# A mixture-of-experts layer: expert 8 also loaded before the routing is known, and the routing tables built on two engines

**Trace summary.** One profiled execution on the slowest core, in us unless ns is written; L12 is line 12 of the kernel. 1 busy time (PEld: TensorE's weight loads), 2 busy tenths in 40 slices (PEclk: granted clock), 3 DMA queues, 4 the chain that ended last, 5 costly groups with the idle time before them and its releaser, 6 DMA issues.

```text
span 1794.9 us, 26032 instructions; the slowest of 8 cores (1748.6 to 1794.9 us)
## 1 busy us (share of the span) xinstructions
PE 1583.1 (88%) x8602; PEld 747.1 (42%) x8602; DVE 681.8 (38%) x1099; ACT 453.4 (25%) x666; POOL 591.6 (33%) x645
## 2 busy tenths in 40 slices
PE   5979979787999687999989987699998899986999
PEld 3434434333444233444433433344443444442444
DVE  5642212211222117777655676322221222221365
ACT  2312212221223112333365411122222222221100
POOL 3232424332445213433350012233323334443231
PEclk9989989988999698999999999899999999998999
DMA  9955695999698976554261459356989969399697
GB/s 251 190 106 107 146 186 131 195 197 208 142 191 176 203 195 197 150 179 142 71 142 41 141 170 212 63 109 122 190 184 187 192 144 211 92 191 216 209 326 276
DMA packets 100528, 304.38 MB, mean 170 GB/s; under 512 B 39335, under 2 KB 39335, under 8 KB 86576
## 3 DMA queue, kind: packets, MB, share of 16 engines
q0 software_dynamic: 65552, 184.73, 55.0%
q1 hardware_dynamic: 34848, 117.98, 18.6%
HBM read 777.07 MB, written 82.84 MB: 479 GB/s over the span
## 4 chain that ended last, share of the span: by engine, by line
PE 68%; DMA 21%; DVE 4%; issue 3%; another core or an unknown queue 2%; ACT 1%; POOL 1%; DVEq 0%; SPq 0%; ACTq 0%; POOLq 0%
DMA xg<-xn_d,tok 16%; PE pb L444 11%; PE pb L350 10%; PE pb L345 9%; PE pb L395 7%; PE pb L373 7%; PE pb L379 6%; PE pb L457 3%; PE pb L468 3%; PE pb L562 3%; PE pb L507 3%; DMA wup<-WuA,idx 2%; PE pb L361 2%; PE pb L303 1%
## 5 line engine op out<-in xcount | busy, mean ns | idle before, releaser
L350 PE MATMUL pb<-xnT,ss 128*128 128x512 bf16 x1024 | 245.4, 383 | 13.5 <-DVE hsh L769 13.5
L345 PE MATMUL pb<-xnT,ss 128*128 128x512 bf16 x1024 | 246.0, 384 | 1.6 <-ACT ssg L641 1.6
L1209 POOL DMA_INDIRECT wdn<-WdA,idx x94 | 92.9, 989 | 457.8 <-PE pb L395 434.4
L444 PE MATMUL pb<-wsd,hsh 128*128 128x512 bf16 x1024 | 223.5, 379 | 0.0
L373 PE MATMUL pb<-wgt,xgT 128*128 128x512 bf16 x752 | 191.5, 401 | 33.2 <-DMA wgt<-WgA,idx 24.3
L769 DVE TENSOR_TENSOR hsh<-ssg,pb 128x512 bf16<-128x512 bf16 x128 | 88.0, 687 | 343.8 <-PE pb L350 272.8
L379 PE MATMUL pb<-wup,xgT 128*128 128x512 bf16 x752 | 187.8, 395 | 33.3 <-DMA wup<-WuA,idx 33.3
L974 DVE TENSOR_TENSOR ht<-sg,pb 128x512 bf16<-128x512 bf16 x94 | 64.6, 688 | 345.1 <-PE pb L379 257.5
L395 PE MATMUL pb<-wdn,hT 128*128 128x512 bf16 x752 | 190.5, 399 | 2.7 <-DVE hT L984 2.7
L641 ACT ACTIVATE ssg<-pb 128x512 bf16<-128x512 f32 x128 | 76.5, 597 | 448.6 <-PE pb L345 314.5
L350 PEld LDWEIGHTS pb<-xnT,ss 128*128 128x128 bf16 x1024 | 100.5, 99 | 138.1 <-issue 21.3
(11 more groups left out here) (204 smaller groups left out, 1704.1 us busy)
## 6 DMA issues: line engine op xcount, KB each, us to landing
y_d<-ysb SPq DMA_DIRECT2D x94, 512.0 KB
xin<-x_in SPq DMA_DIRECT2D x32, 512.0 KB, 12.7
ss<-Ss_d POOLq DMA_DIRECT2D x32, 512.0 KB
xn_d<-xn_tok SPq DMA_DIRECT2D x32, 256.0 KB, 10.6
wsd<-Wsd_d POOLq DMA_DIRECT2D x8, 1024.0 KB
x_d<-xin SPq DMA_DIRECT2D x16, 512.0 KB, 5.6
x1r<-x_d SPq DMA_DIRECT2D x16, 512.0 KB, 5.8
x_d<-x1r SPq DMA_DIRECT2D x16, 512.0 KB, 3.5
```

The costliest lines, as they stand in the source:

```text
L345: m = e.matmul(pb[6][:, :], ss[j % 4][:, ch(kc)], xnT[:, kc, t * 512:(t + 1) * 512], start=(kc == 0), stop=(kc == KC - 1))
L350: m = e.matmul(pb[7][:, :], ss[j % 4][:, ch(8 + kc)], xnT[:, kc, t * 512:(t + 1) * 512], start=(kc == 0), stop=(kc == KC - 1))
L444: m = e.matmul(pb[b + n][:, :], hsh[:, hc, ch(c)], wsd[:, hc * 1024 + n * 512:hc * 1024 + n * 512 + 512], start=(hc == 0), stop=(hc == 15))
L1209: e.indirect_dma_start(out=dst[:, :], out_offset=None, in_=table[:, :], in_offset=bass.IndirectOffsetOnAxis(ap=idx[:, b:b + 1], axis=0), b ...
```

**Timings so far.**

- time, median of 3 runs (lowest, highest): 1876.54 us (1786.85, 1963.81)
- the profiled execution, its own time: 1796.44 us
- its span on the slowest core (core 7); the others: 1794.9 us; 1748.6 to 1785.7 us
- busy on core 7: TensorE, VectorE, GpSimd, ScalarE: 1583.1, 681.8, 591.6, 453.4 us
- moved by DMA, mean rate: 304.38 MB, 170 GB/s
- chain that ended last: TensorE, DMA: 68%, 21%
- first layer on core 7: routing and dispatch; blocks: about 75 to 141 us; 141 to 660 us
- second layer on core 7: routing and dispatch; blocks: about 1090 to 1165 us; 1165 to 1680 us

**Task.**

```python
def ffn(x):                                  # x: 2048 tokens x 1024, for one core
    gates = softmax(x @ Wg.T)                # 16 experts
    scores, inds = top_k(gates, 2)
    scores = scores / sum(scores)
    y_all[e] = (silu(x @ Wgate[e].T) * (x @ Wup[e].T)) @ Wdown[e].T   # hidden size 512
    y = sum over the 2 chosen experts of y_all[e] * score
    shared = (silu(x @ Ws_gate.T) * (x @ Ws_up.T)) @ Ws_down.T        # hidden size 2048
    return y + sigmoid(x @ Wsg.T) * shared

x = x + 0.5 * ffn(layernorm(x))
x = x + linear_attention(layernorm(x))
x = x + 0.5 * ffn(layernorm(x))
```

**Patch.** Expert 8's gate and up weights are loaded by plain DMAs at the end of the layer norm, its down weights after the dispatch of the token rows. Lane 2 begins at the first block of expert 8, runs on to its upper border and then takes the blocks between its lower border and expert 8. Every expert gets a block, even an empty one, so that the three early experts always are the first of their lanes; the first gathers of lanes 0 and 1 are gone. The tables move to the upper half of the region of `xn_tok` and `hsh`, and VectorE waits for the stores of `xn_tok` before it writes them. ScalarE makes the half of `blkB` that VectorE made, `rowA` is made in two halves with a unit's product between them, and `row_list` stands behind one more shared unit. The column of numbers `iotaR` is made once.

```diff
--- before.py
+++ after.py
@@ sizes and places @@
+MID = 8
-R_LG, R_M, R_BE, R_ROW, NRT = 1, 16, 49, 52, 74
+R_LG, R_M, R_BE, R_ROW, NRT = 1, 15, 53, 56, 81
...
-    rowA = at("rowA", W3 + 49152, [128, 32, 128], BF16)
-    blkB = at("blkB", W3 + 57344, [128, 32, 96], BF16)
-    blkE = at("blkE", W3 + 63488, [128, 32, 48], BF16)
-    iotaR = at("iotaR", W3 + 66560, [128, 128])
+    t3 = at("t3", WK + 13024, [128, 32])
+    co, o128 = [at(nm, WK + 13152 + 32 * i, [128, 1]) for i, nm in enumerate(("co", "o128"))]
+
+    rowA = at("rowA", R1 + 32768, [128, 32, 128], BF16)
+    blkB = at("blkB", R1 + 40960, [128, 32, 96], BF16)
+    blkE = at("blkE", R1 + 47104, [128, 32, 48], BF16)
+    iotaR = at("iotaR", WK + 20480, [128, 128])
@@ how far a lane's loads have come @@
         def landed(f, l, step):
 
-            if l < 2:
-                return 16 * (f * 17 + step + 2)
-            return 16 * (f * LSTEPS[l] + step + 1)
+            return 16 * (f * 16 + step + (1 if l < 2 else 2))
@@ TensorE @@
                 e.wait_ge(s_bh, f + 1)
+                e.wait_ge(s_bp, f + 1)
                 for i in range(32):
                     m = e.matmul(pb[5][:, 0:96], rowA[:, i, :], blkB[:, i, :], start=(i == 0), stop=(i == 31))
                 m.then_inc(s_tk, 1)
...
             def blocks(f):
-                for s in range(S_ROUTE[f] + 2, S_ROUTE[f] + 5):
+                for s in range(S_ROUTE[f] + 2, S_ROUTE[f] + 6):
                     shared(f, s)
                 row_list(f)
-                for s in range(S_ROUTE[f] + 5, S_PRE[f]):
+                for s in range(S_ROUTE[f] + 6, S_PRE[f]):
@@ ScalarE @@
+            def block_rows(f):
+                e.wait_ge(s_rt, f * NRT + R_BE)
+                e.activation(blkB[:, :, 0:48], blkE[:, :, :], AF.Copy, scale=iotaP[:, 0:1]).then_inc(s_bp, 1)
+
             def blocks(f):
                 for s in range(S_ROUTE[f] + 2, S_PRE[f]):
+                    if s == S_ROUTE[f] + 5:
+                        block_rows(f)
@@ VectorE, inside route: the blocks' places @@
+                e.tensor_scalar(co[:, :], be[:, MID - 1:MID], ca[:, 0:1], cb[:, 0:1], op0=ALU.max,
+                                op1=ALU.min).then_inc(s_rt, 1)
...
+                e.tensor_tensor(am[:, :], co[:, :], be[:, 15:16], op=ALU.subtract).then_inc(s_rt, 1)
+                e.tensor_scalar(s1[:, :], co[:, :], -128.0, 3968.0, op0=ALU.mult, op1=ALU.add).then_inc(s_rt, 1)
+                e.tensor_scalar(o128[:, :], co[:, :], 128.0, None, op0=ALU.mult).then_inc(s_rt, 1)
...
+                e.tensor_scalar(t3[:, :], blkf[:, :], o128[:, 0:1], -1920.0,
+                                op0=ALU.is_ge, op1=ALU.mult).then_inc(s_rt, 1)
...
@@ VectorE, inside route: the tables @@
                 wait(e, s_tk, f)
-                wait(e, s_bh, f)
-                e.wait_ge(s_rt, b + 48)
+
+                e.wait_ge(d_xn, 256 * (f + 1))
+                e.wait_ge(s_rt, b + 52)
                 e.tensor_tensor(blkE[:, :, :], over_c(iotaB, 32, 48), over_e(blkf, 32, 48),
                                 op=ALU.is_equal).then_inc(s_rt, 1)
                 e.tensor_tensor(posf[:, :], rowf[:, :], blkf[:, :], op=ALU.add).then_inc(s_rt, 1)
-                e.wait_ge(s_rt, b + 49)
-                e.tensor_scalar(blkB[:, :, 0:48], blkE[:, :, :], iotaP[:, 0:1], None,
-                                op0=ALU.mult).then_inc(s_rt, 1)
-                e.wait_ge(s_ir, f + 1)
-                e.tensor_tensor(rowA[:, :, :], over_c(iotaR, 32, 128), over_e(rowf, 32, 128),
-                                op=ALU.is_equal).then_inc(s_rt, 1)
-                e.wait_ge(s_rt, b + 50)
+                e.tensor_tensor(rowA[:, 0:16, :], over_c(iotaR, 16, 128),
+                                bass.AP(rowf, 0, [[32, 128], [1, 16], [0, 128]]), op=ALU.is_equal).then_inc(s_rt, 1)
+                s_mul(f, S_ROUTE[f] + 4)
+                e.tensor_tensor(rowA[:, 16:32, :], over_c(iotaR, 16, 128),
+                                bass.AP(rowf, 16, [[32, 128], [1, 16], [0, 128]]), op=ALU.is_equal).then_inc(s_rt, 1)
+                e.wait_ge(s_rt, b + 54)
...
+                e.tensor_scalar(am[:, :], a128[:, :], 1920.0, None, op0=ALU.add).then_inc(s_rt, 1)
+                s_mul(f, S_ROUTE[f] + 5)
...
-                e.tensor_scalar(same[:, 0:1], eb[:, 0:1], 0.0, None, op0=ALU.is_equal).then_inc(s_rt, 1)
-                e.wait_ge(s_rt, b + 66)
-                e.tensor_scalar(same[:, 46:47], eb[:, 46:47], 15.0, None, op0=ALU.is_equal).then_inc(s_rt, 1)
-                e.memset(bass.AP(same, 16, [[48, 128], [31, 2]]), 0.0).then_inc(s_rt, 1)
-                e.wait_ge(s_rt, b + 68)
+                e.memset(bass.AP(same, 0, [[48, 128], [47, 2]]), 0.0).then_inc(s_rt, 1)
+                e.wait_ge(s_rt, b + 73)
+                e.tensor_scalar(same[:, 16:17], eb[:, 16:17], float(MID), None, op0=ALU.is_equal).then_inc(s_rt, 1)
@@ GpSimd @@
                 if part == 2:
                     e.dma_start(wup[1][:, :], WuA[1920:2048, :]).then_inc(d_up[1], 16)
                     e.dma_start(wdn[1][:, :], WdA[1920:2048, :]).then_inc(d_dn[1], 16)
+                if part == 3:
+                    e.dma_start(wgt[2][:, :], WgA[MID * 128:MID * 128 + 128, :]).then_inc(d_gt[2], 16)
+                    e.dma_start(wup[2][:, :], WuA[MID * 128:MID * 128 + 128, :]).then_inc(d_up[2], 16)
+                if part == 4:
+                    e.dma_start(wdn[2][:, :], WdA[MID * 128:MID * 128 + 128, :]).then_inc(d_dn[2], 16)
...
-                e.iota(iotaR[:, :], pattern=[[1, 128]], base=0, channel_multiplier=0,
-                       allow_small_or_imprecise_dtypes=True).then_inc(s_ir, 1)
...
                 for p in range(LANES):
                     rows_in(f, p)
-                e.wait_ge(d_gt[0], 16 * (f * 17 + 1))
-                load_gate(f, 0)
-                e.wait_ge(d_up[0], 16 * (f * 17 + 1))
-                load_up(f, 0)
-                e.wait_ge(d_dn[0], 16 * (f * 17 + 1))
-                load_down(f, 0)
-                e.wait_ge(d_gt[1], 16 * (f * 17 + 1))
-                load_gate(f, 1)
-                e.wait_ge(d_up[1], 16 * (f * 17 + 1))
-                load_up(f, 1)
-                e.wait_ge(d_dn[1], 16 * (f * 17 + 1))
-                load_down(f, 1)
-                e.wait_ge(s_bh, f + 1)
+                first_experts(4)
+                ss_after(f, 14 if f == 0 else 0, min(16, S_PRE[f]))
+                e.wait_ge(d_gt[2], 16 * (f * 16 + 1))
                 load_gate(f, 2)
+                e.wait_ge(d_up[2], 16 * (f * 16 + 1))
                 load_up(f, 2)
-                ss_after(f, 14 if f == 0 else 0, min(16, S_PRE[f]))
+                ss_after(f, 16, S_PRE[f])
+                e.wait_ge(d_dn[2], 16 * (f * 16 + 1))
                 load_down(f, 2)
...
+            e.iota(iotaR[:, :], pattern=[[1, 128]], base=0, channel_multiplier=0,
+                   allow_small_or_imprecise_dtypes=True).then_inc(s_c, 1)
...
+            e.memset(iotaJ[:, 0:1], -1.0).then_inc(s_c, 1)
...
                 if c in (10, 12, 14):
                     first_experts((c - 10) // 2)
+            e.wait_ge(s_nx, 16)
+            first_experts(3)
             blocks(0)
...
             e.wait_ge(s_nx, 48)
             first_experts(2)
+            first_experts(3)
             blocks(1)
```

More of the change, by code:

```diff
@@ L232, in build @@
         s_xz = sem("s_xz")
-        s_ir, s_bh, s_tk = sem("s_ir"), sem("s_bh"), sem("s_tk")
+        s_bp, s_bh, s_tk = sem("s_bp"), sem("s_bh"), sem("s_tk")
         s_bx, s_bxe, s_g, s_u, s_sl = sem("s_bx"), sem("s_bxe"), sem("s_g"), sem("s_u"), sem("s_sl")
@@ L793, in route @@
                 else:
-                    e.wait_ge(s_c, 10)
+                    e.wait_ge(s_c, 12)
                 L3 = bass.AP(rL, 0, [[272, 128], [17, 16], [1, 16]])
@@ L880, in route @@
                 e.scalar_tensor_tensor(cb[:, :], ca[:, :], 15.0, cb[:, :], op0=ALU.add, op1=ALU.min).then_inc(s_rt, 1)
-                e.tensor_tensor(am[:, :], ca[:, :], be[:, 15:16], op=ALU.subtract).then_inc(s_rt, 1)
                 e.wait_ge(s_rt, b + 36)
                 e.tensor_copy(blkf[:, :], blki[:, :]).then_inc(s_rt, 1)
-                e.tensor_scalar(s1[:, :], ca[:, :], -128.0, 2048.0, op0=ALU.mult, op1=ALU.add).then_inc(s_rt, 1)
                 e.tensor_scalar(a128[:, :], ca[:, :], 128.0, None, op0=ALU.mult).then_inc(s_rt, 1)
@@ L886, in route @@
                 e.wait_ge(s_rt, b + 37)
+                e.tensor_scalar(co[:, :], be[:, MID - 1:MID], ca[:, 0:1], cb[:, 0:1], op0=ALU.max,
+                                op1=ALU.min).then_inc(s_rt, 1)
                 e.tensor_scalar(b128[:, :], cb[:, :], 128.0, None, op0=ALU.mult).then_inc(s_rt, 1)
                 e.wait_ge(s_rt, b + 38)
+                e.tensor_tensor(rowf[:, :], posf[:, :], blkf[:, :], op=ALU.subtract).then_inc(s_rt, 1)
+                e.wait_ge(s_rt, b + 40)
+                e.tensor_tensor(am[:, :], co[:, :], be[:, 15:16], op=ALU.subtract).then_inc(s_rt, 1)
@@ L889, in route @@
```

(97 more changed lines are left out.)

**Estimate beforehand.** The prediction took TensorE as the limit between layer norm and blocks, with DMA full in the first layer until about 95 us. Its terms, -5.5 + 8 - 9.5 - 5 = -12 us from 1876.54, gave 1862 us, range 1770 to 1895.

**Effect.** Change in run time: +0.64%.

The changed kernel is slower, by a little: the ratio of its time to that of the kernel before is 1.0064, 95% interval 1.0041 to 1.0087. The profiled execution took 1794.4 us, with a span of 1792.8 us on core 7.

What follows compares the result with a forecast made beforehand.

Steps and rivals of the forecast that it cites:

- The row list of the first layer: End of first layer norm: expert 8's 2 MB delay unit 16's slice; TensorE waits until about 110 us, 8 us worse.
- The blocks: Blocks of both layers: as many experts loaded, except lane 2's first, loaded in a quieter stretch ahead; 5 us better.
- the way to the other side: Blocks: early weights and lane 2's new order make loads collide; slowest core 40 us longer, 1917 us; chance 0.10.
- The stall on an unknown queue: Behind the dispatch: an engine stands 7.95 and 11.18 us; three of nine gathers stay, half saved, 9.5 us better.
- The wait of the second layer: Before the second row list: moving VectorE's blkB half and one shared unit fills about 5.5 of 7.0 us idle.

**Why the prediction was wrong.**

The prediction was a gain of 12 us, 0.6%, taken off the 1876.54 us of three runs; the median of 20 runs of the same kernel is 1798.68 us. Measured was 0.64% slower, with an interval of 0.41% to 0.87%, 7 to 16 us of 1790. Its sum had four terms.

**The row list of the first layer, forecast 8 us worse: this is the term that failed, by its size and by its path, and the main cause of the measured outcome.** The prediction had seen that the weights of expert 8 would stand in the full DMA queue ahead of the slice that unit 16 needs, and that unit 16 now stands in front of the row list. It let TensorE wait for the slice until about 110 us. On core 7 TensorE waited until 117.0 us, and its wait grew from 7.0 to 24.1 us, by 17 us and not by 8; the row list came at 121.8 us, 101.8 us before, 3.45 us of it for the unit that now stands in front. The path was another than the one foreseen. What was missed is the other half of the change: the tables were moved onto the rows of `xn_tok`, so VectorE waited 13.9 us for their stores, which stand in the same full queue; GpSimd, and with it the issue of the slice (96.7 us before, 111.0 us after), stood behind VectorE. When the slice was issued, the early weights had landed, and the DMA engines had been idle from 108 us on. The path that was foreseen was too short as well: with the tables clear of unstored rows, so that the queue alone held the slice, TensorE waited until 116.1 us, because from 95 to 115 us the full queue moved 146 to 181 GB/s, not 193, and stores and slices stood in it beside the 2 MB. With both undone (early weights behind the slice, tables clear of unstored rows) the row list came 10.6 us earlier, at 110.4 us, and the ratio to the kernel before fell from 1.0064 to 0.9996: 12 us, as much as the whole loss. With the tables moved alone the row list stayed at 120.3 us and the ratio at 1.0061; with the weights moved alone they were 116.6 us and 1.0047. Over five kernels with the new order and the early load, 15 us of row list went with about 15 us of time.

**The blocks, forecast 5 us better: wrong in sign for the cores that now set the end.** The prediction took the early load for a gain and named the new order of lane 2 only as the way to the other side. The blocks gained nothing from the load: without any early load of expert 8 they took 508.9 and 513.5 us on core 7 in the two layers, with it 511.5 and 513.3 us. Two profiles of one chip say the same in the mean of the eight cores: 499.0 and 510.6 us without the load, 501.3 and 510.8 us with it (issued behind the slices, with the slices ahead of `blkB`). The order cost cores 1, 5 and 6 between 24 and 27 us, in two kernels that differ in that alone, where lane 2's last two experts of the first layer are fetched at steps 10 to 13 of 16, when lanes 0 and 1 change theirs, and no longer at steps 4 to 7 (a step is one block in each lane). On core 5 the time was lost at just these steps: 37 us more there, 24 us less at steps 5 to 7. Core 7's loads moved in the same way without a cost, so the rule behind it is not complete. Without the early load the order moved the end of the kernel by 4 us only (1786.4 us with the old order, 1790.5 us with the new, the latter from two runs), since core 7, alone at the end before, was 3 us shorter. In the changed kernel it weighs more, because there core 7 ends at 1785.4 us and cores 5 and 6 at 1793.3 and 1797.0 us (medians of 17 runs). Taking off each core what the order cost it in that pair, core 7 would be the longest again, at 1788.4 us: an estimate of 9 us for the end, 9 of about 11.5 us lost. The changed kernel with the old order was not run, so this is not shown. Since the end is the longest of eight cores, this and the 12 us of the late row list are not to be added: either correction alone (the second by this estimate) brings the end near the time before. That is the way to the other side which the prediction named, at a tenth to a quarter of the 40 us that it gave; the clock in the blocks moved from 0.92 to 0.91 on core 7 and from 0.94 to 0.92 on core 5. On core 7, for which the prediction was worked out, what was gained and lost about cancelled (1794.9 us before, 1792.8 us after, one profile each); that another core can become the slowest was left out.

**The stall on an unknown queue, forecast 9.5 us better: right, and too small.** The prediction counted half of the 7.95 and 11.18 us for which an engine stood behind the dispatch. The stretch from the row list to the first block became 11.1 us shorter on core 7 in the first layer and 13.2 us in the second. 3.45 us of each is the unit that moved ahead of the row list, which leaves 7.6 and 9.7 us, 17 us in all, instead of half of 19. On core 5 it was 18.5 and 5.5 us. The stretch is 26.5 us in the first layer on every core of all seven kernels in which lanes 0 and 1 have no first gather. Which part of the change ends the stall was not tried by itself: in the profile before it lies beside nine weight gathers issued back to back, six of which are gone.

**The wait of the second layer, forecast 5.5 us better: right in size, not in its parts.** It fell from 7.0 to 2.5 us, 4.5 us. The moved unit is 3.45 us of it. Of the 3.22 us that ScalarE took over from VectorE only 0.5 us arrived: from `blkE` to the row list it took 9.67 us before and 9.18 us after, since the halves of `rowA` took 2.28 and 4.25 us beside GpSimd's product, and the whole 4.41 us before.

With no early load and the old order, and all the rest of the change kept, the kernel ran at 0.9961 of the time before (0.9940 to 0.9981), though its first row list was still 14 us late. So the dispatch without its stall and the shorter wait in the second layer are a gain; the late row list, and beside it the order, turned it into a loss.

**What to carry to other kernels.**

A load issued early is not free when the DMA engines are full: what is issued after it comes later (here 2 MB put the last store back by 7 to 10 us), so look at what the next instruction in each engine's order needs, and put that load first. A buffer given a second use takes over every transfer that still reads it; where two such delays end at the same wait, removing one alone shows little, and only both together do. When lanes load in turns, the same number of loads at other steps can cost one core 26 us and spare another, so the change has to be worked out for each core, since the slowest one may be another afterwards.

**What the runs showed of the hardware.**

VectorE and GpSimd held each other up on the tables. `rowA` took 4.41 us in one piece before; its halves took 2.28 and 4.25 us after. The second began at 108.94 us while GpSimd's product ran, GpSimd ended at 111.04 us, and the half ended 2.15 us after that, at 113.19 us. GpSimd's product, 2.76 us beside VectorE's `tensor_scalar` before, took 4.77 us beside the first half, a `tensor_tensor`. The Trainium skill says in "GPSIMD Engine Reference", section Specifications, that GpSimd shares its SBUF interfaces with VectorE and contends with VectorE instructions that have two SBUF inputs or run in a 2-port mode. The lengths here agree for the two-input case. The two halves of `rowA` took 6.5 us together, 2.1 us more than the whole before.

Stores issued by SyncE waited with loads issued by GpSimd: the last store of `xn_tok` landed at 104.2 us with 2 MB of weights in front, and at 97.3 us in the kernel before. In the pair that differs in the place of the weights alone it landed at 107.6 us with them in front and at 97.9 us without. The Trainium skill, "DMA: Bandwidth & Descriptors", section "Issuing engines are not separate DMA queues", says that DMAs of all issuing engines run on the same 16 DMA engines and interleave. The 7 and 10 us here agree.

After 24 us of idle TensorE's granted clock was 0.50, the level of 1.2 GHz, and the first eight products took 3.23 us instead of 1.89 us, so the wait cost 1.3 us beyond its length. After 11.75 us of idle, in the kernel with the early weights behind the slices and the tables clear of unstored rows, the next two groups of products and the row list started at 105.89, 109.25 and 111.99 us; at 1.73 us a group that is 2.6 us late.
